# Edge network of a graph kernel: u - v and the neighbour mask from 59-deep matmuls in two row halves of the array, compares of 1,024 columns

### What does this kernel compute?

```python
mask = (adj > 0.0).astype(x.dtype)
W1a, W1b = (W1[:F], W1[F:])
xj_proj = x @ W1a
diff = x[:, :, None, :] - x[:, None, :, :]
h = jax.nn.relu(xj_proj[:, :, None, :] + diff @ W1b + b1)
hm = jnp.einsum('bjkh,bjk->bjh', h, mask)
deg = jnp.sum(mask, axis=-1)
return hm @ W2 + deg[..., None] * b2
```

### What does the change do?

A unit is now eight hidden channels (1,024 columns, two PSUM banks), 24 units a graph and three in a ring. Four matmuls of 256 columns make a unit: two per row half of the array, each 59 rows deep. Of the 59 rows, 32 multiply the mask with an identity, three carry bf16 parts of u, and 24 carry bf16 parts of -v against fixed indicator rows. PSUM so holds u - v with the mask in it. ScalarE takes Sign of a unit and VectorE compares a unit with zero, in turn, one instruction each. Sign's -1 and +1 are set right by halved weights and one matmul with ones at two places per graph. DMAs build the stationary operand (masks and -v) and the u rows of the moving operand for each graph; it lies where x and adjT were, so both are loaded again after the loop. The three projections take ring slots of their own. The core of the diff:

```diff
+                    link(dve.tensor_scalar(t.away[:, here], pos[:], HUGE, -HUGE, ALU.mult, ALU.add))
...
-BANKS = HID // 4
-KINDS = "DADADDADADADDADA"
-DONE = {k: [sum(KINDS[b % 16] == k for b in range(n)) for n in range(BANKS + 1)] for k in "DA"}
-A_LAG = 3
-PROJECT_AT = (9, 17, 25)
-SPAN = HID // 4
-ORDER = sorted(range(BANKS), key=lambda b: b + (A_LAG + 0.5 if KINDS[b % 16] == "A" else 0))
-RING, CMPS, SIGNS = 6, 12, 7
-RED_LAG = 8
+UNITS = HID // 8
+HALF = P // 2
+ROWS = 96
+KINDS = "AD" * (UNITS // 2)
+SEQ = [0, 1, 2, 3, 4, 5, "uT", 6, 7, 8, 9, 10, 11, "vT", 12, 13, 14, 15, 16, 17, "uv", 18, 19, 20, 21, 22, 23]
+EXTRA = ("uT", "vT", "uv")
+DONE = {k: [sum(KINDS[u] == k for u in range(n)) for n in range(UNITS + 1)] for k in "DA"}
+RING, CMPS, LOW = 3, 6, 16
+TAKE_HIGH_AT, TAKE_LOW_AT = 4, 20
+STRIP = 32
+U_ROW, V_ROW, DEPTH = STRIP, STRIP + 3, STRIP + 3 + 3 * 8
...
+        still = sb("still", [P, 2, 2, UNITS, P], BF16)
+        cmps = sb("cmps", [P, CMPS, 8, P], BF16)
...
+        moving = t.home[:].bitcast(BF16).rearrange("p (x q a l b j) -> p x q a l b j", x=2, q=2, a=2, l=8, b=12)[:, 0]
+        bank = pb("bank", [P, RING, 2, 8, HALF], F32)
+        red = pb("red", [P, 1024], F32)
...
+            def stationary(g, p):
+                at_least(sp, bcast, UNITS * (g - 1))
+                for half in range(2):
+                    for q in range(2):
+                        at = HALF * half + STRIP * q
+                        sp.dma_start(still[HALF * half:HALF * half + STRIP, p, q],
+                                     t.away[at:at + STRIP, flat(g), :].broadcast_to([STRIP, UNITS, P])).then_inc(still_in[p], 16)
+                sp.wait_ge(pool, split_v(g))
+                for half in range(2):
+                    for q in range(2):
+                        for s in range(3):
+                            row = HALF * half + V_ROW + 8 * s
+                            for a in range(2):
+                                sp.dma_start(still[row:row + 8, p, q, 12 * a:12 * a + 12, :],
+                                             vparts[:, p, s, a * P:a * P + P]).then_inc(still_in[p], 16)
+
+            def flatten(g, p, a):
+
+                at_least(sp, bcast, UNITS * (g - 1) + 12 * (a + 1))
+                for half in range(2):
+                    for q in range(2):
+                        for s in range(3):
+                            row = HALF * half + U_ROW + s
+                            at = a * P + half * HALF + q * STRIP
+                            sp.dma_start(moving[row:row + 1, q, a].rearrange("o l b j -> o (l b) j"),
+                                         uparts[:, p, s, at:at + STRIP]).then_inc(u_in[a], 16)
+
...
+                        if KINDS[e] == "A":
+                            act.wait_ge(bcast, g * UNITS + e + 1)
+                            n = g * UNITS + e - CMPS + 1
+                            at_least(act, reduced, n)
+                            act.activation(cmps[:, e % CMPS].rearrange("p l (h j) -> p h l j", h=2), bank[:, s % RING], ACT.Sign).then_inc(signed, 1)
+                        if e == TAKE_HIGH_AT and not (known(g) and g == 0):
+                            take_high(g - 1)
+                        if e == TAKE_LOW_AT:
+                            take_low(g)
...
+            dve.wait_ge(ind_in, 16 * 24)
+            for half in range(2):
+                rows = slice(HALF * half, HALF * half + STRIP)
+                last = link(dve.tensor_copy(moving[rows].rearrange("p q a l b j -> p (q a l b) j"),
+                                            t.eyeb[rows, rows].unsqueeze(1).broadcast_to([STRIP, 2 * HID, STRIP])))
...
+                        dve.wait_ge(bcast, g * UNITS + e + 1)
+                        n = g * UNITS + e - CMPS + 1
+                        at_least(dve, reduced, n)
+                        dve.tensor_scalar(cmps[:, e % CMPS].rearrange("p l (h j) -> p h l j", h=2), bank[:, s % RING],
+                                          0.0, None, ALU.is_gt).then_inc(compared, 1)
             pair_loop(dve, body)
...
             def reduce(g, p, n):
 
-                b = ORDER[n]
-                k = KINDS[b % 16]
-                pe.wait_ge(compared if k == "D" else cmp_done, g * DONE[k][BANKS] + DONE[k][b] + 1)
                 if n == 0:
-                    pe.wait_ge(pool, g * POOL + 10)
-                    after(pe, sums_done, g, 1, 0)
-                if n == FIRST_HIGH and not (isinstance(g, int) and g == B - 1):
-                    pe.wait_ge(uv_sb, 4 * (g + 2))
-                for h in range(4):
-                    ins = pe.matmul(red[:, 4 * b + h], cmps[:, n % CMPS, h], one_v[:, p, 4 * b + h], start=True, stop=True)
-                ins.then_inc(reduced, 1)
+                    pe.wait_ge(pool, made_one_v(g))
+                    at_least(pe, low_taken, g)
+                if n == LOW:
+                    at_least(pe, high_taken, g)
+                if n in (0, LOW):
+                    units = slice(0, LOW // 2) if n == 0 else slice(LOW // 2, UNITS // 2)
+                    cols = lambda v: v.rearrange("p (u t x) -> p u t x", t=2, x=32)[:, units, 0]
+                    pe.matmul(cols(red[:, 0:4 * HID]), t.ones[:], cols(one_v[:, p].rearrange("p h s -> p (h s)")),
+                              start=True, stop=False, skip_group_check=True)
+                for l in range(8):
+                    h = 8 * n + l
+                    last = pe.matmul(red[:, 4 * h:4 * h + 4], cmps[:, n % CMPS, l], one_v[:, p, h], start=False, stop=True,
+                                     skip_group_check=True)
+                last.then_inc(reduced, 1)
...
+                    for s, e in enumerate(SEQ):
+                        before = SEQ[s - RING]
+                        if s >= RING:
+                            consumed(g, before)
+                        elif not (known(g) and g == 0):
+                            consumed(g - 1, before)
+                        if e in EXTRA:
+                            if e != "uv" and ahead(g, 2):
+                                pe.wait_ge(x_in[p], 16 * (i + 2))
+                                project(p, e, s % RING)
+                            if e == "uv" and ahead(g, 1):
+                                project(1 - p, e, s % RING)
+                        else:
+                            if e == 0:
+                                pe.wait_ge(still_in[p], STILL_IN * (i + 1))
+                            if e % 12 == 0:
+                                pe.wait_ge(u_in[e // 12], U_IN * (g + 1))
+                            a, b = divmod(e, 12)
+                            for q in range(2):
+                                for half in range(2):
+                                    rows = slice(HALF * half, HALF * half + DEPTH)
+                                    last = pe.matmul(bank[:, s % RING, half, :, STRIP * q:STRIP * q + STRIP], still[rows, p, q, e],
+                                                     moving[rows, q, a, :, b], start=True, stop=True)
+                            last.then_inc(bcast, 1)
+                        if before not in EXTRA:
+                            if s >= RING:
+                                reduce(g, p, before)
+                            elif not (known(g) and g == 0):
+                                reduce(g - 1, 1 - p, before)
             pair_loop(pe, body)
-            for n in range(BANKS - RED_LAG, BANKS):
-                reduce(B - 1, 1, n)
-
-
-def edge_out(nc, t, W2, b2):
+            for e in SEQ[-RING:]:
+                consumed(B - 1, e)
+                reduce(B - 1, 1, e)
...
+            sp.dma_start(t.xs[:], x).then_inc(x_in, 16)
+            sp.dma_start(t.adjT[:], adjT).then_inc(adj_in, 16)
+            sp.wait_ge(adj_in, 16)
...
-            xs = sb("xs", [P, B, C], F32)
-            adjT = sb("adjT", [P, B, P], F32)
+            home = sb("home", [P, 64 * HID], F32)
+            xs = home[:, 0:B * C].rearrange("p (g c) -> p g c", c=C)
+            adjT = home[:, B * C:B * (C + P)].rearrange("p (g k) -> p g k", k=P)
             negV = sb("negV", [P, B, P], BF16)
...
-        neighbours(nc, t, d["adj"], d["adjT"], d["mask"], d["x"], d["ident"])
-        with nc.sbuf_tensor("hm", [P, B, HID], F32) as hm:
-            t.hm = hm
-            edge_mlp(nc, t, d["xT"], d["W1"], d["b1"])
-            edge_out(nc, t, d["W2"], d["b2"])
+        with nc.sbuf_tensor("away", [P, B, P], BF16) as away:
+            t.away = away
+            neighbours(nc, t, d["adj"], d["adjT"], d["mask"], d["ident"])
+            with nc.sbuf_tensor("hm", [P, B, HID], F32) as hm:
+                t.hm = hm
+                edge_mlp(nc, t, d["xT"], d["W1"], d["b1"])
+                edge_out(nc, t, d["W2"], d["b2"], d["x"], d["adjT"])
```

More of the change, by code:

```diff
@@ L54, in layer_norm, with neighbours @@
     link(dve.tensor_tensor(out=xs[:], in0=xs[:], in1=wide(stat[:, 0, :]), op=ALU.mult))
-def neighbours(nc, t, adj, adjT, mask, x, ident):
+def neighbours(nc, t, adj, adjT, mask, ident):
     G = 8
```

(280 more changed lines are left out.)

102 lines of the change are left out of this document (19 added, 83 removed).

### What did one profiled run look like?

How to read it: one execution, slowest core, us unless ns; L and a number is a source line. 1 busy time by engine, 2 the same in 40 slices (tenths; PEclk the granted TensorE clock), 3 DMA queues, 4 the chain that set the end, 5 groups by cost and what they waited for, 6 DMA issues and landing times. The chain is left out here.

```text
span 5022.5 us, 129617 instructions
## 1 busy us (share of the span) xinstructions
PE 3634.9 (72%) x38500; PEld 2296.0 (46%) x39200; DVE 4018.8 (80%) x10055; ACT 2919.1 (58%) x8034; POOL 838.3 (17%) x1188
## 2 busy tenths in 40 slices
PE   0188888888888888865000888888888888888564
PEld 0054444444444444544000555555555555555432
DVE  7798888888888888636998888888888888888534
ACT  0088887888887888500000666666666666666211
POOL 0033333333333333312001000000000000000100
PEclk9999999899999899755555999999999999999776
DMA  2000000000000000000000000000000000000000
GB/s 76 11 9 6 7 8 7 7 8 7 7 8 7 6 8 7 4 1 0 0 0 0 4 3 2 2 2 3 2 2 2 3 2 2 2 2 2 5 0 17
DMA packets 87170, 31.54 MB, mean 6 GB/s; under 512 B 80481, under 2 KB 85410, under 8 KB 86434
## 3 DMA queue, kind: packets, MB, share of 16 engines
q1 hardware_dynamic: 86818, 28.39, 2.3%
HBM read 13.59 MB, written 2.10 MB: 3 GB/s over the span
## 5 line engine op out<-in xcount | busy, mean ns | idle before, releaser
L351 ACT ACTIVATE signs<-bank,negv 128x128 bf16<-128x128 f32 x5376 | 1446.0, 416 | 320.8 <-PE bank L450 316.4
L959 ACT CAST q_copies<-q_cnt 128x768 bf16<-128x768 f32 x1408 | 1105.9, 798 | 573.1 <-PE q_cnt L1080 497.3
L389 DVE TENSOR_TENSOR cmps<-bank,uv 128x512 bf16<-128x512 f32 x1728 | 1145.6, 678 | 284.6 <-PE bank L452 152.1
L450 PE MATMUL bank<-rows,pick 128*128 128x512 bf16 x2722 | 1050.1, 401 | 168.4 <-DVE cmps L389 149.5
L435 PEld LDWEIGHTS sums_scratch<-one_v,cmps 128*128 128x128 bf16 x12288 | 717.7, 98 | 713.9 <-issue 176.2
L1076 PE MATMUL q_cnt<-q_base,ones 128*128 128x384 bf16 x2816 | 707.6, 333 | 144.5 <-ACT q_copies L959 111.3
L435 PE MATMUL sums_scratch<-one_v,cmps 128*128 128x4 bf16 x12288 | 755.5, 166 | 68.9 <-ACT sums L328 60.5
L994 DVE TENSOR_TENSOR q_above<-q_srow,q_xg 128x512 bf16<-128x512 f32 x1024 | 698.2, 682 | 87.7 <-issue 77.3
L452 PE MATMUL bank<-away,eyeb 128*128 128x512 bf16 x1728 | 692.6, 401 | 33.0 <-DVE cmps L389 11.4
L1080 PE MATMUL q_cnt<-q_nv,q_above 128*128 128x384 bf16 x2816 | 699.7, 331 | 0.0
L1093 PEld LDWEIGHTS q_aggp<-q_gap,q_clips 128*128 128x128 bf16 x12288 | 586.3, 97 | 189.6 <-issue 9.3
(11 more groups left out here) (254 smaller groups left out, 3634.2 us busy)
## 6 DMA issues: line engine op xcount, KB each, us to landing
q_rows<-Sparts SPq DMA_DIRECT2D x768, 4.0 KB, 1.7
rows<-uTparts SPq DMA_DIRECT2D x576, 12.0 KB, 2.0
adjc<-in_adj SPq DMA_DIRECT2D x8, 512.0 KB, 3.6
adjT<-in_adjT SPq DMA_DIRECT2D x1, 4096.0 KB, 18.4
rows<-uTparts SPq DMA_DIRECT2D x192, 8.0 KB, 1.8
rows<-uTparts SPq DMA_DIRECT2D x192, 4.0 KB, 1.8
xs<-in_x SPq DMA_DIRECT2D x1, 2048.0 KB, 9.1
xTg<-in_xT SPq DMA_DIRECT2D x64, 32.0 KB, 2.1
```

Of the source, the lines that this page charges most:

```text
L351: ins = act.activation(signs[:, n % SIGNS, h], bank[:, b % RING, h], ACT.Sign, bias=negv[:, p, 4 * b + h:4 * b + h + 1])
L389: ins = dve.tensor_tensor(out=cmp, in0=bank[:, b % RING], in1=v, op=ALU.is_gt)
L450: ins = pe.matmul(bank[:, b % RING], t.pick[:, q], rows[:, p, c * P:(c + 4) * P], start=True, stop=not mine)
L959: act.copy(copies[:, n % COPIES].rearrange("p c s i -> p c (s i)"), cnt[:, n % 2, :, 0:3 * P]).then_inc(taken, 1)
```

### What were the times without the change?

| what | value |
| --- | --- |
| measured time, median of 3 runs | 5025.49 us (5024.15 to 5042.88) |
| span of the profiled execution | 5022.5 us |
| TensorE (PE) busy over the span | 3634.9 us (72%), 38500 matmuls |
| VectorE (DVE) busy | 4018.8 us (80%) |
| ScalarE (ACT) busy | 2919.1 us (58%) |
| GpSimd (POOL) busy | 838.3 us (17%) |
| DMA queue q1 | 86818 packets, 28.39 MB, 2.3% of 16 engines' span |

### What happened to the run time?

The edit cost 12.5% of the run time.

The changed kernel takes 5661.72 us (5655.48 to 5665.35) against 5025.74 us: 1.125 times the time before (95% interval 1.1228 to 1.127), slower.

A forecast was written before the change was run, and what follows sets the result against it. TensorE was to bound the kernel at 22 us a graph, 7.4 less than 29.4, saving 470 us over 64 graphs against about 45 us of added work: 4,600 us predicted, range 4,410 to 4,840, chance of faster 0.87.

The forecast's parts named there:

- VectorE and ScalarE were to fall well below a graph's time: Edge loop: twelve VectorE compares take 14 us a graph, ScalarE's Signs and copies 15 us, both below 29.4 us.
- the 29.4 that the prediction counted from 51 copies: Edge loop before the change: 51 sums copies in 1500 us make 29.4 us a graph, about 1,870 us for 64.
- TensorE was to become the limit: Edge loop: with VectorE and ScalarE relieved, TensorE sets the pace, at 22 us a graph.
- The 22 us: TensorE per graph: 18 us of units with weight loads, near 2.5 us for projection slots, and some ring stalls.
- 0.75 forecast: TensorE per unit: 0.43 us of columns plus 0.22 us for eight reductions, lifted from 0.65 to about 0.75 us by weight loads.
- About 45 us were forecast: Added cost against the loop's gain: filling the operand before the loop, the added mask operation, reloading x and adjT.
- The rival that the prediction named: DMA's small packets at three times 10 us a graph: graphs wait some 31 us, about 5,170 us; chance of slower 0.10.

### Why was the prediction wrong?

The prediction gave 4,600 us, faster, and the change made the kernel slower, 5661.7 us. The main cause is the issue of DMAs on the SyncE queue: the new operands need 53 DMAs a graph in place of 16, each holds the queue for 0.55 to 0.88 us, and the 37 us that this takes are longer than the 28.9 us that a whole graph took before. With the -v and u rows laid out so that one DMA carries what two did, 29 DMAs a graph with the same bytes, the kernel took 4776.2 us: 24 issues fewer a graph took 886 us off. That the merged pieces are twice as long explains little of it, since half the pieces in as many DMAs took off only 132 us.

- VectorE and ScalarE were to fall well below a graph's time: right. A compare of 1,024 columns took 1,224 ns against 1.2 us forecast, a Sign 1,025 ns against 1.05, and both engines were busy under 40% of the loop. The graph's time before was 28.9 us (1,848 us over 64) and not the 29.4 that the prediction counted from 51 copies.
- TensorE was to become the limit, at about 22 us a graph: this step failed. The sum counted engine work and left out the queue that feeds it, though the trace before had 15 DMAs issued in 9.39 us; 53 at that rate are 33 us, already over a graph's time. Measured was 37.8 us a graph (2,417 us over 64), of which TensorE stood waiting some 14 us for the u rows. TensorE became the limit only where issues were merged (4776.2 us) or the loads were left out (4756.8 us).
- The 22 us were themselves a little short: with the loads left out TensorE took 23.4 us a graph. A unit took 0.84 us against 0.75 forecast: the eight reductions began 0.54 us after the unit's first matmul, where 0.43 us was forecast, and took 0.30 us where 0.22 was. Their weight loads began only with them, both at 1217.27 us; in the kernel before, weight loads began at 900.00 us for reductions at 900.21.
- About 45 us were forecast for filling the operand, the added mask operation and the reloads: it was 72 us, 67 of them before the first unit. There too the queue has its part: 24 DMAs that copy indicator rows were issued one after another in 21.8 us.
- The rival that the prediction named, a graph that waits for the u rows' DMAs, had the right place and the wrong price: some 7,700 small packets at 21 ns over sixteen engines, 10 us a graph, or three times that. The DMA engines were busy 22% of the loop, 8.3 us of a graph's 37.8, and with half the packets in as many DMAs the kernel still took 5529.3 us. The price lay in how many DMAs are issued, and hardly in what they move. So the rival's 5,170 us was too low as well.

The Trainium skill's page "DMA: Bandwidth & Descriptors" says in its section "Issuing engines are not separate DMA queues" that starting DMAs from several engines saves only the sequencer's time to start them, "which is usually small relative to the DMA itself". The first half agrees with the runs: with twelve DMAs a graph moved to ScalarE's queue the DMA engines did the same work and the kernel took 5176.1 us. The "usually small" does not fit the 6 KB DMAs of the u rows: 0.63 us of issue stands against 1.9 us from issue to landing.

Issues on one queue follow one another, while the landings overlap: at 0.63 us an issue, the next DMAs start before one has landed after 1.9 us. So the sum of the issues set the loop's time.

What stays open is why the reductions' weight loads wait for the 59-row matmuls; it was read from the timeline and not tried.

### What carries over to other kernels?

Count the DMAs of a loop's turn and multiply by the issue time that the trace shows for that queue, as for any engine; here 53 x 0.7 us was longer than the work of any engine. A low DMA share with an issuing queue that never pauses is the sign of it. What helped most here is a layout in which one DMA carries what several did (0.949 of the time before); a second issuing queue alone helped less (1.029, still slower than before).

### What did the hardware show?

- In the loop an issue cost nearly the same whatever it carried: 0.63 us for 6 KB and for 3 KB of u rows, 0.73 us for 24 KB and 0.67 us for 12 KB of -v, 0.87 us for 192 KB and 0.74 us for 96 KB of the mask. This has an end: the 24 indicator DMAs of the set-up, 48 KB each, took 0.91 us apiece in 8 pieces of 6 KB and 1.84 us apiece in 768 pieces of 64 B. The cause of this was not tried.
- On ScalarE an issue took 0.68 us and ran beside the Sign issued before it.
- The granted clock was 1.00, the 2.4 GHz level, over the changed loop, both with TensorE busy 185 of 300 us and with it busy all 300 with the loads left out. In the loop before it was 0.91 on average, at 255 of 300 us. In one place it was 0.50, the 1.2 GHz level, from 935 to 940 us, after TensorE had been busy only 3.16 and 2.00 us of the two stretches of 5 us ahead, and 1.00 again from 945 us. In the changed loop it stayed at 1.00 through waits of 14 us a graph. What makes the difference stays open.
